# Passage into attention: batch 0's second scores placed among the first scores of batches 1 and 2, with four places for queries and keys

**Profile.** The page is one execution under the profiler, slowest core; times in us unless marked ns, Lnnn a source line. Parts: engine busy times, 40 slices in busy tenths (PEclk is TensorE's granted clock), DMA queues, the critical chain, the costliest instruction groups (busy, mean ns, idle before and its releaser), DMA issues.

```text
span 260.5 us, 5344 instructions
## 1 busy us (share of the span) xinstructions
PE 221.3 (85%) x1794; PEld 168.1 (65%) x1794; DVE 203.0 (78%) x530; ACT 135.2 (52%) x308; POOL 112.6 (43%) x143
## 2 busy tenths in 40 slices
PE   6479598999999966698999889698997989999981
PEld 6369587978988943466777777587754635545550
DVE  3857869999999779748898788487486868898965
ACT  1341417765664554565777668276756314426250
POOL 1201154655665453474587443948365135010101
PEclk9759999999999999979999999799998899999995
DMA  3999000567959900025445450000000000101103
GB/s 104 247 337 150 1 0 0 92 132 125 113 109 194 151 2 2 0 70 109 99 96 95 91 94 2 3 3 2 3 0 3 1 0 3 45 1 45 45 3 106
DMA packets 22828, 17.43 MB, mean 67 GB/s; under 512 B 3089, under 2 KB 22162, under 8 KB 22802
## 3 DMA queue, kind: packets, MB, share of 16 engines
q1 hardware_dynamic: 21200, 15.81, 30.3%
q10 hardware_dynamic: 1602, 1.29, 2.2%
HBM read 6.03 MB, written 1.57 MB: 29 GB/s over the span
## 4 chain that ended last, share of the span: by engine, by line
PE 44%; DVE 13%; issue 7%; POOL 3%; ACT 2%; DVEq 0%; POOLq 0%; ACTq 0%
PE bank L1563 8%; PE bank L1733 7%; PE bank L1614 7%; DVE nmax L1073 6%; PE bank L1503 5%; PE bank L1534 3%; PE bank L1515 2%; PE bank L1401 2%; PE bank L1598 1%; PE bank L1582 1%; PE bank L1754 1%; PE bank L1536 1%; PE bank L1548 1%; DVE o_norm L1106 1%; DVE rest_ring L972 1%
## 5 line engine op out<-in xcount | busy, mean ns | idle before, releaser
L1073 DVE TENSOR_REDUCE nmax<-bank 128x3 f32<-128x384 f32 x64 | 45.4, 752 | 15.5 <-PE bank L1503 15.5
L732 ACT ACTIVATE pt_ring<-bank 128x384 f32<-128x384 f32 x96 | 42.1, 492 | 14.6 <-PE bank L1536 13.6
L1401 PE MATMUL bank<-xs_ring,toep 128*128 128x192 f32 x256 | 47.3, 334 | 1.2 <-DVE xs_ring L941 1.2
L530 POOL TENSOR_SCALAR_AFFINE_SELECT pt_ring<-pt_ring 128x512 f32<-128x512 f32 x48 | 31.1, 651 | 33.0 <-ACT pt_ring L732 33.0
L1401 PEld LDWEIGHTS bank<-xs_ring,toep 128*128 128x128 f32 x256 | 43.1, 195 | 3.3 <-issue 2.1
L487 POOL TENSOR_TENSOR parts<-rest_ring,parts 96x512 bf16<-96x512 f32 x16 | 20.8, 1300 | 22.1 <-ACT parts L664 22.1
L1503 PE MATMUL bank<-stack 128*128 128x128 bf16 (+1 forms) x288 | 23.2, 225 | 4.4 <-DVE nmax L1073 2.8
L1534 PE MATMUL bank<-stack 97*128 97x256 bf16 x96 | 23.7, 281 | 1.3 <-ACT pt_ring L732 1.3
L1503 PEld LDWEIGHTS bank<-stack 128*128 128x128 bf16 (+1 forms) x288 | 18.0, 101 | 10.1 <-issue 6.5
L1733 PE MATMUL bank<-parts,w_b 128*96 128x512 f32 (+1 forms) x60 | 23.1, 492 | 1.5 <-issue 1.3
L1563 PE MATMUL bank<-pt_ring,v_ring 128*32 128x128 f32 (+1 forms) x448 | 22.8, 330 | 1.4 <-POOL pt_ring L530 1.4
(11 more groups left out here) (145 smaller groups left out, 431.1 us busy)
## 6 DMA issues: line engine op xcount, KB each, us to landing
stack<-parts SPq DMA_DIRECT2D x96, 96.0 KB, 3.6
tok<-in_x_tok SPq DMA_DIRECT2D x4, 384.0 KB, 12.1
stack<-in_const SPq DMA_DIRECT2D x1, 1152.0 KB, 18.6
out<-xs_ring SPq DMA_DIRECT2D x4, 288.0 KB, 2.6
stack<-in_x ACTq DMA_DIRECT2D x2, 384.0 KB, 8.5
stack<-in_const SPq DMA_DIRECT2D x1, 576.0 KB, 5.9
stack<-nmax_t SPq DMA_DIRECT2D x32, 1.5 KB
stack<-in_x SPq DMA_DIRECT2D x2, 192.0 KB, 4.3
```

Source lines behind the costliest of these rows:

```text
L530: nc.gpsimd.affine_select(out=v, in_=v, compare_op=ALU.is_ge, fill=0.0, base=0, pattern=[[0, 2], [0, 2], [1, P]], channel_multiplier=-1).t ...
L732: nc.scalar.activation(pt_ring[:, b % 2, h, :], bank[:, 3 + h % 2, 0:T + P], ACT.Exp, scale=float(HD) ** -0.5).then_inc(s_exp, 1)
L1073: last = nc.vector.tensor_reduce(nmax[:, b % 2, k:k + 3], bank[:, 0:3, first:first + (t + 1) * P], op=ALU.max, axis=AX.X, negate=True)
L1401: last = nc.tensor.matmul(dst, w, xs_ring[:, s, p, k].rearrange("p b c -> p (b c)"), start=(part == 0 and p == 0), stop=(part == 1 and p = ...
```

**Old kernel.**

- time, median of 3: 262.39 us (262.16 to 265.4)
- the profiled execution's own time: 262.38 us
- its span in the profile: 260.5 us
- TensorE matmuls busy: 221.3 us, 85%
- VectorE busy: 203.0 us, 78%
- ScalarE busy: 135.2 us, 52%
- GpSimd busy: 112.6 us, 43%
- chain that ended last: TensorE, VectorE, issue: 44%, 13%, 7%

**Task.**

```python
# x: (16, 96, 16, 16): 16 batches, 96 channels, 256 tokens
x = x + depthwise_conv_11x11(group_norm(x))
t = to_tokens(x)                                   # (16, 256, 96)
# attention: 6 heads of 16
qkv = layer_norm(t) @ w_attn
q, k = rope(q), rope(k)
wei = softmax(where(causal, q @ k.T / 4, -inf))    # per head, 256 x 256
t = t + (wei @ v) @ w_proj
# feed-forward, signs of centred weights, absmax per group of 3 batches
t = t + bitlinear(gelu(bitlinear(layer_norm(t), W1, b1)), W2, b2)
```

**Patch.** Four engines get another order of calls in the passage and in steps 0 to 2 of attention. On TensorE `scores_k(0, ..)` moves forward among the first scores of batches 1 and 2, the projection of batch 15 moves forward, and the transposes of the queries and keys of batch 12 move back behind the first scores of batch 2, those of batch 13 into step 1. VectorE and ScalarE follow: exponentials of batch 0 are spread, batch 13's cosines and rotation go into VectorE's step 0, its first cast into ScalarE's step 1, its subtraction into VectorE's step 2. `qk_ring` has four places instead of two, and ScalarE's copy into it waits for the rotation four batches back instead of two. `weighted_values` waits for one subtraction fewer at first. The amount of work is the same.

```diff
--- before.py
+++ after.py
@@ -160,7 +160,7 @@
         wa = sb("wa", [C, 3 * C])
         wp = sb("wp", [C, C])
         centre = sb("centre", [C, C])
-        qk_ring = sb("qk_ring", [P, 2, N_ROPE])
+        qk_ring = sb("qk_ring", [P, 4, N_ROPE])
         rc_ring = sb("rc_ring", [P, 2, N_ROPE])
         rs_ring = sb("rs_ring", [P, 2, N_ROPE])
         qr_ring = sb("qr_ring", [P, 2, N_ROPE])
@@ -476,7 +476,7 @@
 
                 wait(pool, s_qk, b + 1)
                 wait(pool, s_rope, b - 1)
-                swapped = qk_ring[:, u, :].rearrange("p (n t) -> p n t", t=2)[:, :, ::-1]
+                swapped = qk_ring[:, b % 4, :].rearrange("p (n t) -> p n t", t=2)[:, :, ::-1]
                 nc.gpsimd.tensor_tensor(rs_ring[:, u, :].rearrange("p (n t) -> p n t", t=2), swapped,
                                         cst[:, O_SIN:O_SIN + N_ROPE].rearrange("p (n t) -> p n t", t=2),
                                         ALU.mult).then_inc(s_rsin, 1)
@@ -545,10 +545,12 @@
                 select(n, 2)
                 if n == 14:
                     second_rstd(1)
+                if n in (1, 2):
+                    third(0, PAIRS - 2, n - 1)
                 if n in (3, 4):
                     third(0, PAIRS - 1, n - 3)
                 if n + RING - 1 < B:
-                    if n in (3, 4):
+                    if n in (1, 2, 3, 4):
                         pool.wait_ge(s_p2, 2 * PAIRS - 4 + n)
                     clear_row(n + RING - 1)
                     pool.wait_ge(s_qzero, n)
@@ -574,15 +576,13 @@
             ln_rstds(0, PAIRS - 1)
             sines(0, PAIRS - 2, 0)
             third(0, PAIRS - 3, 1)
-            sines(0, PAIRS - 2, 1)
-            third(0, PAIRS - 2, 0)
-            sines(0, PAIRS - 1, 0)
             pool.wait_ge(s_vones, 1)
             values(0)
+            sines(0, PAIRS - 2, 1)
             select(0, 0)
             select(0, 1)
             select(0, 2)
-            third(0, PAIRS - 2, 1)
+            sines(0, PAIRS - 1, 0)
             for n in range(1, B):
                 step_b(n)
 
@@ -642,8 +642,8 @@
 
                 b = 2 * (n0 + 2 * i) + u
                 wait(act, s_qkv, b + 1)
-                wait(act, s_rope, b - 1)
-                nc.scalar.copy(qk_ring[:, u, :].rearrange("p (t c) -> p t c", t=NT),
+                wait(act, s_rope, b - 3)
+                nc.scalar.copy(qk_ring[:, b % 4, :].rearrange("p (t c) -> p t c", t=NT),
                                bank[:, 5:7, 0:2 * C]).then_inc(s_qk, 1)
                 nc.scalar.copy(v_all[:, ds(b, 1), :, :].rearrange("p o t c -> p (o t) c"),
                                bank[:, 5:7, 2 * C:3 * C]).then_inc(s_vc, 1)
@@ -752,6 +752,8 @@
                 exps(n, 1)
                 if n >= 2:
                     norm_out(n - 2)
+                if n == 2:
+                    second_cast(0, PAIRS - 2, 1)
                 if n in (3, 4):
                     second_cast(0, PAIRS - 1, n - 3)
                 if n == 9:
@@ -768,6 +770,8 @@
                 exps(n, 2)
                 if n == 13:
                     channel_major(1, 0)
+                if n == 1:
+                    first_parts(0, PAIRS - 2, 1)
                 if n in (2, 3):
                     first_parts(0, PAIRS - 1, n - 2)
 
@@ -799,21 +803,18 @@
 
             qkv_out(0, PAIRS - 2, 1)
             max_out(0)
+            second_cast(0, PAIRS - 3, 1)
             ln_apply(0, PAIRS - 1)
-            second_cast(0, PAIRS - 3, 1)
             ln_out(0, PAIRS - 1)
-            first_parts(0, PAIRS - 2, 0)
+            exps(0, 0)
             qkv_out(0, PAIRS - 1, 0)
             max_out(1)
-            first_parts(0, PAIRS - 2, 1)
+            exps(0, 1)
+            qkv_out(0, PAIRS - 1, 1)
+            exps(0, 2)
+            first_parts(0, PAIRS - 2, 0)
+            max_out(2)
             second_cast(0, PAIRS - 2, 0)
-
-            exps(0, 0)
-            qkv_out(0, PAIRS - 1, 1)
-            second_cast(0, PAIRS - 2, 1)
-            exps(0, 1)
-            max_out(2)
-            exps(0, 2)
             for n in range(1, B):
                 step_b(n)
 
@@ -961,7 +962,7 @@
                 b = 2 * (n0 + 2 * i) + u
                 dve.wait_ge(s_qk, b + 1)
                 wait(dve, s_rope, b - 1)
-                nc.vector.tensor_tensor(rc_ring[:, u, :], qk_ring[:, u, :], cst[:, O_COS:O_COS + N_ROPE],
+                nc.vector.tensor_tensor(rc_ring[:, u, :], qk_ring[:, b % 4, :], cst[:, O_COS:O_COS + N_ROPE],
                                         ALU.mult).then_inc(s_rcos, 1)
 
             def second_parts(i, n0, u):
@@ -1119,14 +1120,18 @@
                 last.then_inc(s_l2st, 1)
 
             def step_b(n):
+                if n == 0:
+                    cosines(0, PAIRS - 2, 1)
                 if n >= 2:
                     normalise_o(n - 2)
+                if n == 2:
+                    second_parts(0, PAIRS - 2, 1)
                 if n in (3, 4):
                     second_parts(0, PAIRS - 1, n - 3)
                 if n + 3 < B:
                     maxima(n + 3, 0)
                 if n == 0:
-                    second_parts(0, PAIRS - 2, 1)
+                    second_parts(0, PAIRS - 2, 0)
                 if n in (1, 2):
                     cosines(0, PAIRS - 1, n - 1)
                 if n >= 3:
@@ -1135,6 +1140,8 @@
                     weight_means()
                 if n + 3 < B:
                     maxima(n + 3, 1)
+                if n == 0:
+                    rotate(0, PAIRS - 2, 1)
                 if n in (1, 2):
                     rotate(0, PAIRS - 1, n - 1)
                 if n in (4, 5):
@@ -1163,15 +1170,12 @@
 
             add_conv(0, n)
             ln_stats(0, n)
+            second_parts(0, n - 2, 1)
+            maxima(1, 0)
             cosines(0, n - 1, 0)
-            second_parts(0, n - 2, 1)
+            maxima(1, 1)
+            maxima(2, 0)
             rotate(0, n - 1, 0)
-            maxima(1, 0)
-            cosines(0, n - 1, 1)
-            maxima(1, 1)
-            second_parts(0, n - 1, 0)
-            rotate(0, n - 1, 1)
-            maxima(2, 0)
             maxima(2, 1)
             for n in range(B - 2):
                 step_b(n)
@@ -1555,7 +1559,7 @@
                 pe.wait_ge(s_v, b + 1)
                 wait(pe, s_o, b)
 
-                pe.wait_ge(s_rest, min(B, B - 2 + max(0, b - 1)))
+                pe.wait_ge(s_rest, min(B, B - 3 + b))
                 for row, h, keys, first, n, to in PV_ORDER:
                     rows = slice(2 * HD * row, 2 * HD * (row + 1))
                     begins = keys == 0
@@ -1655,10 +1659,10 @@
                     pe.wait_ge(s_on, B - 2)
                     pe.wait_ge(s_mtc, B)
                     hidden_row(0)
-                if n in (2, 3):
+                if n in (1, 2, 3):
 
                     pe.wait_ge(s_o, n)
-                    transpose_qk(0, PAIRS - 1, n - 2)
+                    transpose_qk(0, (2 * PAIRS - 4 + n) // 2, n % 2)
                 scores_k(n, 2)
                 if n == 6:
                     pe.wait_ge(s_wmean, 1)
@@ -1699,23 +1703,21 @@
             transpose_max(0)
             scores_q(1, 0)
             transpose_ln(0, n)
-            transpose_qk(0, n - 1, 0)
             scores_q(1, 1)
+            pe.wait_ge(s_tok, PAIRS)
+            pe.wait_ge(s_lt, PAIRS)
+            scores_k(0, 0)
             project_qkv(0, n, 0)
             transpose_max(1)
             scores_q(2, 0)
-            transpose_qk(0, n - 1, 1)
+            scores_k(0, 1)
+            project_qkv(0, n, 1)
+            scores_k(0, 2)
             scores_q(2, 1)
-
-            pe.wait_ge(s_tok, PAIRS)
-            pe.wait_ge(s_lt, PAIRS)
-            scores_k(0, 0)
+            transpose_qk(0, n - 1, 0)
             scores_q(3, 0)
-            project_qkv(0, n, 1)
-            scores_k(0, 1)
+            transpose_max(2)
             scores_q(3, 1)
-            transpose_max(2)
-            scores_k(0, 2)
             for n in range(1, B):
                 step_b(n)
```

**After the run.** The kernel now needs 1.0% less time.

The changed kernel took 262.86 us, the median of 20 runs (258.37 to 265.15); 20 runs of the kernel before on the same chips had a median of 263.48 us (261.73 to 267.14). The ratio is 0.9895, with a 95% interval of 0.9847 to 0.9943. This ratio compares only the runs within 1.5% of each kernel's fastest, of which the change has fewer and better ones, so it shows more gain than the medians do (0.6 us). The means of the two sets of 20 differ by 0.90 us with a standard error of 0.52 us, so these runs alone hardly tell the gain from nothing. Over all runs of this study the medians are 264.7 us (85 runs) and 263.3 us (26).

The account below looks back on a forecast made before the run. The loop of first scores and VectorE's maxima through three banks was taken to set the passage's pace, not TensorE. 262.4 - 1.2 (passage) + 0.6 (steps 1 and 2) = 261.8 us, range 260.2 to 263.4, clock left open.

Parts of the forecast that it names:

- Direction and size: Whole kernel: faster, from 262.4 to 261.8 us; chance 0.95 for within 2%, 0.03 for faster by more.
- The loop of first scores and maxima: Passage, three banks, TensorE and VectorE alternating: maxima(1,1) begins about 0.8 us earlier, maxima(2,1) about 0.6 us later.
- Gained 1.2 us, paid back 0.6 us: Passage without batch 13's subtraction and batch 0's exponentials: scores_q(5,0) 1.2 us earlier; nearly full steps 1 and 2 pay 0.6.
- The clock: Granted at 0.68 in 110 to 115 us, costing about 1 us: won if denser order holds it, otherwise more may be lost.

Follow-up runs that it names:

- the two traces that are most alike: The changed kernel run again unedited (median 263.99 us) and the kernel before with only four places in qk_ring (264.63 us); their spans are 257.0 and 258.0 us.
- second run: The changed kernel with 32 small products where TensorE idles in its passage, run once more: median 261.70 us in 12 runs.

**Why the prediction was right, and which of its steps were not.**

**Direction and size: right, the closeness by luck.** 261.8 us was forecast for a kernel of 262.4 us, a gain of 0.6 us; the medians of 20 runs each differ by 0.6 us (263.48 and 262.86 us). The means of the same runs differ by 0.90 us with a standard error of 0.52 us, so agreement to a tenth is chance. In the two traces that are most alike the change is 0.54 us shorter from the last layer norm statistics to batch 6, and the same from there to batch 12. The main cause: batch 13's transposes and subtraction are out of the passage, VectorE reaches `normalise_o(0)` in step 2 sooner, and TensorE's wait for it falls from 0.92 to 0.37 us. With small products (matmuls whose result is never read) that kept TensorE busy, and so at the full clock throughout, the same was seen: the changed kernel with batch 13 kept in the passage waited 0.92 us and took 30.97 us over this stretch, the whole change waited 0.37 us and took 30.42. A little under half of it (0.25 us) is a rotation that starts ahead of a select of GpSimd instead of behind it.

**The loop of first scores and maxima: right in direction.** It was said that batch 1's second maxima would begin 0.8 us earlier and batch 2's second maxima 0.6 us later. They began 0.4 to 0.5 us earlier (6.40 and 6.53 us after the statistics, from 6.92) and 0.3 to 0.5 us later (12.12 and 12.25, from 11.79).

**Gained 1.2 us, paid back 0.6 us: wrong as a path, though the sum came out.** The first scores of batch 4 were to end 1.0 us earlier, those of batch 5 to start 1.2 us earlier, and steps 1 and 2 to pay 0.6 us for the moved work. In the two traces that are alike the first scores of batch 4 started 0.15 us earlier and those of batch 5 no earlier (24.84 us after the statistics, from 24.83). The transposes in step 1 cost 0.3 us of TensorE's time and took back what had been gained up to there; the subtraction in step 2 held up nothing that ended later. The gain came behind these scores, at the wait for `normalise_o`, which the prediction did not name. What placing batch 0's second scores earlier gives by itself is not settled: 0.15 us up to batch 4 in these traces, up to 0.5 us with products at the full clock, where the products had also delayed the old order.

**The clock: rightly called the open term, and it is the larger one.** The estimate was 1 us for one dip. In the change, small products that kept TensorE busy while it waited took 6.8 us of low clock out of the passage and 1.5 us off it (31.91 to 30.42 us). The change did not keep the clock up: its two traces ran low for 10.2 and 6.8 us in this stretch, two of the old order for 3.4 and one for 6.8. One of the low stretches follows a wait of 1.24 us that the change itself made, by putting a cast ahead of the layer norm scaling on ScalarE; with the scaling first again that low stretch was gone.

**Missed: GpSimd against VectorE.** In the old order GpSimd's third part of batch 13 stands right ahead of step 1 and pushes its selects and sines onto VectorE's cosines of batch 14, which then take 2.38 or 2.39 us instead of 0.55. With products in the old order, moving batch 13 out of the passage shortened those cosines to 0.93 us and the way to batch 4's second maxima by 1.43 us. In two traces of the old order with the low clock at the end of the passage the cosines slipped in ahead of the select and the collision did not show: 32.4 us with the dip there, 33.2 us with an earlier dip and the collision. One explanation fell on the way: that the four places matter (alone 264.63 us, as before). The other, that moving batch 13 is the whole gain, is neither shown nor ruled out: alone it took 264.39 us, in a trace that ran low for 13.7 us.

The Trainium skill, *SBUF — State Buffer*, section "SBUF: two separate sides", says that a VectorE operation with two SBUF inputs and a GpSimd operation that reads SBUF share a pair of ports by exclusive lock: whichever starts first holds it for the whole instruction, while the other blocks. The traces agree: cosines that start before a select take 0.55 us and the select 0.91 instead of 0.64, cosines that start behind one take longer. They show one thing more: where several GpSimd operations follow each other without a pause, the cosines (2.39 us) end 0.4 us after the last of them.

**Open.** Over all runs the mean of the change is 1.45 us (standard error 0.5) below that of the kernel before, 262.96 to 264.41 us, leaving out one run of 326.94 us. The passage accounts for 0.54 us of it in like traces. The rest may go with where low clock falls, at the start and behind batch 12, or be chance; no run told these apart. A distance of the old order with no low clock at all was not obtained either.

**What to carry to other kernels.**

Where TensorE waits for short stretches again and again, ask what the clock does next before asking what a reordering saves: here 6.8 us at the low clock cost 1.5 us, nearly three times what the reordering gained. Look at operations of two engines side by side for one whose duration differs from place to place (0.55, 0.93, 2.69 us for one shape): its neighbour's order is then worth more than its own. Products put in to hold the clock can cost time of their own (0.4 us in the old order's passage), so compare only kernels that have them in the same places. Compare traces by the distance between two of their own landmarks, and only at like clocks, when whole times scatter by more than ten times the gain that is looked for.

**What the runs showed of the hardware.**

TensorE's clock fell to 0.50 though TensorE never waited longer than 1.64 us in the passage: in the first trace of the change it was busy 2.70 of 5 us ahead of one fall and 2.10 of 5 us in the window that holds the next; in its second trace 2.29 of 5 us (105 to 110 us) ahead of a fall at 111.3 us. With products it was busy 4.35 to 4.78 of 5 us and the clock stayed at 1.00:

```profile
95.00:100.00 5.00, 4.35 (x34) 3.34 (x32) 3.16 (x13) 2.78 (x9) 2.43 (x4) 1.00 0.18 24
100.00:105.00 5.00, 4.78 (x47) 4.24 (x45) 3.90 (x5) 2.84 (x9) 2.80 (x4) 1.00 0.01 2
...
110.00:115.00 5.00, 4.40 (x52) 4.18 (x50) 4.66 (x7) 1.75 (x4) 1.15 (x3) 1.00 0.18 43
```

(windows of the change with products, second run). Little work was not always followed by a fall: the kernel before was busy 3.20 of the 5 us from 100 to 105 us and kept 1.00 until 111.8 us. The same program's runs differ in when it falls: the two traces of the kernel before have it at 111.8 and at 107.7 us, for 3.4 and 6.8 us. The Trainium skill, *TensorE: Matmul & The Clock Gate*, section "What's actually happening", names two levels, 1.2 and 2.4 GHz; the traces agree, their clock is 0.50 or 1.00 of full speed and every figure between is an average over a window.
